# Distances of a message-passing layer from one block-diagonal product, with every engine's order of work rewritten

**Profiler page.** One profiled execution on the slowest core, in us unless ns is written; L12 is line 12 of the kernel. 1 busy time (PEld: TensorE's weight loads), 2 busy tenths in 40 slices (PEclk: granted clock), 3 DMA queues, 4 the chain that ended last, 5 costly groups with the idle time before them and its releaser, 6 DMA issues.

```text
span 1056.1 us, 21972 instructions
## 1 busy us (share of the span) xinstructions
PE 961.8 (91%) x6784; PEld 886.0 (84%) x6784; DVE 893.4 (85%) x3388; ACT 757.8 (72%) x1602; POOL 335.2 (32%) x301
## 2 busy tenths in 40 slices
PE   2589999999989999999989999899998999999984
PEld 1479889889988998888988989888897899989883
DVE  7778988899888999798988899889988898998643
ACT  3367777778867777777777877677886777788752
POOL 3233333333322333332333333233332233333100
PEclk9779999999999999999999999999999999999998
DMA  4000011011101101101110110110110111000000
GB/s 150 21 21 20 13 31 32 21 32 31 32 12 31 31 21 31 32 12 30 31 29 25 31 31 11 33 31 21 31 31 14 30 31 31 21 11 11 11 11 20
DMA packets 53272, 29.04 MB, mean 28 GB/s; under 512 B 2338, under 2 KB 52898, under 8 KB 53026
## 3 DMA queue, kind: packets, MB, share of 16 engines
q1 hardware_dynamic: 53154, 27.55, 8.9%
HBM read 19.15 MB, written 8.39 MB: 26 GB/s over the span
## 4 chain that ended last, share of the span: by engine, by line
PE 53%; DVE 17%; ACT 14%; issue 10%; DVEq 0%; POOL 0%; ACTq 0%
PE bank_a L846 5%; PE bank_conv L851 5%; PE bank_a L840 5%; PE bank_conv L853 4%; PE bank_conv L852 4%; ACT h L390 4%; ACT rz L475 3%; PE bank_c L846 3%; PE bank_hn L846 3%; DVE st L593 2%; PE bank_r L852 2%; PE bank_r L851 2%; DVE zd L742 2%; PE bank_r L853 2%; PE bank_z L851 2%
## 5 line engine op out<-in xcount | busy, mean ns | idle before, releaser
L851 PE MATMUL bank_conv<-c_hi,w_hi 128*128 128x264 f32 (+1 forms) x544 | 164.2, 302 | 10.4 <-ACT pe_sb L485 9.3
L852 PE MATMUL bank_conv<-c_lo,w_hi 128*128 128x264 f32 (+1 forms) x544 | 156.6, 288 | 0.0
L853 PE MATMUL bank_conv<-c_hi,w_lo 128*128 128x264 f32 (+1 forms) x544 | 156.6, 288 | 0.0
L345 POOL TENSOR_TENSOR x2b<-x,b_bc 128x512 f32<-128x512 f32 x32 | 41.3, 1290 | 289.0 <-issue 216.9
L851 PEld LDWEIGHTS bank_conv<-c_hi,w_hi 128*128 128x128 f32 x544 | 103.2, 190 | 16.8 <-ACT pe_sb L485 15.0
L851 PE MATMUL bank_conv<-cs_hi,w_hi 128*128 128x256 f32 x288 | 92.7, 322 | 21.2 <-DVE cs_lo L750 21.2
L852 PEld LDWEIGHTS bank_conv<-c_lo,w_hi 128*128 128x128 f32 x544 | 102.9, 189 | 0.0
L853 PEld LDWEIGHTS bank_conv<-c_hi,w_lo 128*128 128x128 f32 x544 | 102.5, 188 | 0.0
L390 ACT ACTIVATE z<-cc,nmq,q 128x128 f32<-128x128 f32 x64 | 28.1, 486 | 94.4 <-DVE nmq L754 94.4
L372 POOL TENSOR_TENSOR rs<-pin,neg_half 128x4 f32<-128x4 f32 x32 | 32.2, 1008 | 173.4 <-DVE pin L781 173.4
L593 DVE BATCH_NORM_STATS2 st<-x 128x6 f32<-128x128 f32 x384 | 82.8, 278 | 2.2
(11 more groups left out here) (217 smaller groups left out, 3207.7 us busy)
## 6 DMA issues: line engine op xcount, KB each, us to landing
x_in<-in_x SPq DMA_DIRECT2D x32, 256.0 KB, 2.9
adj_in<-in_adj SPq DMA_DIRECT2D x32, 256.0 KB, 3.2
out<-x SPq DMA_DIRECT2D x32, 256.0 KB, 2.3
w_raw<-in_conv_t SPq DMA_DIRECT2D x1, 1088.0 KB
w_raw<-in_ih_t SPq DMA_DIRECT2D x1, 384.0 KB
w_raw<-in_hh_t SPq DMA_DIRECT2D x1, 192.0 KB
b_bc<-in_rows SPq DMA_DIRECT2D x2, 64.0 KB, 2.8
w<-in_w_t SPq DMA_DIRECT2D x1, 64.0 KB, 3.0
```

The costliest lines, as they stand in the source:

```text
L345: nc.gpsimd.tensor_tensor(x2b[:], x2[:], b2_bc[:].unsqueeze(1).broadcast_to([P, G, P]), ALU.add).then_inc(S["x2b_done"], 1)
L851: nc.tensor.matmul(dst, w_hi[:, w], hi, start=start, stop=False)
L852: nc.tensor.matmul(dst, w_hi[:, w], lo, start=False, stop=False)
L853: return nc.tensor.matmul(dst, w_lo[:, w], hi, start=False, stop=stop)
```

**Timings so far.**

- time, median of 3 (lowest to highest): 1057.74 us (1056.87 to 1058.37)
- profiled execution: time, span: 1057.84 us, 1056.1 us
- PE busy, matmuls: 961.8 us (91%), 6784
- DVE busy: 893.4 us (85%), 3388 instructions
- ACT busy: 757.8 us (72%), 1602 instructions
- POOL busy: 335.2 us (32%), 301 instructions
- granted PE clock, mean: 0.981
- chain that ended last: PE 53%, DVE 17%, ACT 14%, issue 10%
- DMA: 28 GB/s

**Computes.**

```python
xc = transpose(h, (0, 2, 1))
c = relu(bn(conv1d(xc, conv1_w, 0)))
x_conv = relu(bn(conv1d(c, conv2_w, 8)) + xc)           # 17 taps
s = h @ w_se.T + b_se                                   # 3 columns
sq = sum(s * s, -1)
dist = sq[:, :, None] + sq[:, None, :] - 2.0 * s @ s.T
A = exp(-dist) * adj
msg = relu(h @ w_msg.T + b_msg)
x_nmp = A @ msg
gi = concat([x_conv, x_nmp]) @ w_ih.T + b_ih;  gh = h @ w_hh.T + b_hh
r, z = sigmoid(gi_r + gh_r), sigmoid(gi_z + gh_z)
n = tanh(gi_n + r * gh_n)
x = x + (1 - z) * n + z * h
```

**Patch.**

`w_se` becomes six more columns of the message weights (plus two for constants), so one float32 product of 136 columns per graph gives messages and `s`, node-major. The message bias and `b_se` are added on VectorE in the same instruction that moves the product out of PSUM. From `s` and the squares, VectorE and ScalarE make split high and low parts in slots of 32 columns per graph (`dl`, `dr`); two transposes turn them, `dlt` and a block-diagonal `drt` are copied out, and one product of 128 x 512 gives the distances of all four graphs. `bank_r` and `bank_b` become one allocation of two banks that the new products use across both. The order of instructions on every engine is new, work of several groups is interleaved in smaller pieces, the pipeline starts its PE part one step earlier and ends its VectorE part one step later, most of the redundant waits are gone, and the constants are loaded in two batches.

```diff
 # PE
-                    split_product(XB[:], W_SE, ht_hi[:, p], ht_lo[:, p], True, True).then_inc(S["se_done"], 1)
...
-                    nc.tensor.matmul(GR[:], ones[:], bm3[:], start=True, stop=True, skip_group_check=True)
-                    for g in range(G):
-                        last = nc.tensor.matmul(GR[:, g], ht[:, p, g], w_raw[:, W_MSG], start=False, stop=True,
-                                                skip_group_check=True)
-                    last.then_inc(S["msg_psum"], 1)
...
-                    per_graph(XB, lambda g: dl[:, g], lambda g: dr[:, g]).then_inc(S["dist_done"], 1)
...
+                    wait(pe, S["ge_done"], k + 1)
+                    wait(pe, S["x4_done"], k)
+                    for g in range(G):
+                        last = nc.tensor.matmul(MSG_S[:, g // 2, g % 2], ht[:, q, g], w_ms, start=True, stop=True)
+                    last.then_inc(S["msg_psum"], 1)
...
+                    nc.tensor.transpose(DLT, flat(dl).bitcast(f32), ident[:]).then_inc(S["l_psum"], 1)
...
+                    nc.tensor.transpose(DRT, flat(dr).bitcast(f32), ident[:]).then_inc(S["r_psum"], 1)
...
+                    nc.tensor.matmul(flat(XB), dlt[:], flat(drt), start=True, stop=True).then_inc(S["dist_done"], 1)
 # ScalarE
-                    nc.scalar.activation(dl[0:32], XB[0:32], ACT.Identity, bias=bse[0:32, 0:1]).then_inc(S["dl_s"], 1)
-                    nc.scalar.activation(dl[32:64], XB[32:64], ACT.Square, bias=bse[32:64, 0:1]).then_inc(S["dl_q"], 1)
...
-                    nc.scalar.activation(dr[64:96], XB[64:96], ACT.Square, bias=bse[64:96, 0:1]).then_inc(S["dr_q"], 1)
...
+                    nc.scalar.activation(pair(dr, 0, 2), both(S_ONE), ACT.Copy).then_inc(S["r_hi_done"], 1)
...
+                    nc.scalar.activation(pair(dl, 0, 1), both(P), ACT.Copy).then_inc(S["l_hi_done"], 1)
...
+                    for g in range(G):
+                        last = nc.scalar.activation(drt[KROWS * g:KROWS * (g + 1), g], DRT[KROWS * g:KROWS * (g + 1)], ACT.Copy)
+                    last.then_inc(S["drt_done"], 1)
 # VectorE
-                    nc.vector.tensor_scalar(dr[0:32], dl[0:32], 2.0, None, ALU.mult).then_inc(S["dr_s"], 1)
...
+                    nc.vector.tensor_tensor(mp[:, :, 0:MS].rearrange("p (b g) c -> p b g c", b=2), MSG_S,
+                                            bms[:].unsqueeze(1).unsqueeze(1).broadcast_to([P, 2, 2, MS]), ALU.add).then_inc(S["mp_done"], 1)
...
+                    nc.vector.scalar_tensor_tensor(s_sq[:], mp[:, :, S_A:S_ONE], -0.5, mp[:, :, S_A:S_ONE], ALU.mult,
+                                                   ALU.mult).then_inc(S["ssq_done"], 1)
...
+                    nc.vector.tensor_reduce(mp[:, :, P:MP:MS - P], s_sq[:].unsqueeze(2).broadcast_to([P, G, 2, S_DIM]), AX.X,
+                                            ALU.add).then_inc(S["sq_done"], 1)
...
+                    nc.vector.tensor_tensor(pair(dl, 2, 1), both(P), pair(dl, 0, 1).bitcast(f32), ALU.subtract).then_inc(S["l_lo_done"], 1)
...
+                    nc.vector.tensor_copy(dlt[:], DLT).then_inc(S["dlt_done"], 1)
...
+                    nc.vector.tensor_tensor(pair(dr, 1, 2), both(S_ONE), pair(dr, 0, 2).bitcast(f32),
+                                            ALU.subtract).then_inc(S["r_lo_done"], 1)
```

More of the change, by code:

```diff
@@ L41 @@
 DEG_EPS = 1e-8
-W_CONV2, W_CONV1, W_MSG, W_SE, W_IH, W_HH = 0, TAPS, TAPS + 1, TAPS + 2, TAPS + 3, TAPS + 9
-W_SUM = TAPS + 12
-NW = W_SUM + O_TAPS
+W_CONV2, W_CONV1, W_IH, W_HH = 0, TAPS, TAPS + 1, TAPS + 7
+W_SUM = TAPS + 10
+N_SPLIT = W_SUM + O_TAPS
+W_MSG, W_SE = N_SPLIT, N_SPLIT + 1
+NW = N_SPLIT + 2
+S_DIM = 3
+S_A, S_ONE, S_B = P + 1, P + 4, P + 5
+MS = S_B + S_DIM
+MP = MS + 1
+SLOT = S_DIM + 2
+KROWS = 32
+N_FIRST, N_CONSTS, N_WEIGHTS = 3, 8, 7
 VECS = ["gamma", "beta", "bn1_g", "bn1_b", "bn1_m", "bn1_v", "bn2_g", "bn2_b", "bn2_m", "bn2_v",
@@ L172, in graph_net @@
         msg = sb("msg", [P, G, P])
-        dl = sb("dl", [96, G, P])
-        dr = sb("dr", [96, G, P])
+        mp = sb("mp", [P, G, MP])
+        s_sq = sb("s_sq", [P, G, S_DIM])
+        dl = sb("dl", [P, G, KROWS], f32r)
+        dr = sb("dr", [P, G, KROWS], f32r)
+        dlt = sb("dlt", [P, P], f32r)
+        drt = sb("drt", [P, G, P], f32r)
         m3 = sb("m3", [P, G, P])
@@ L213, in parity, with inner, mask_cols, pair @@
             return t.rearrange("p g (i two) -> p g i two", two=2)[:, :, :, i]
+        def inner(t):
+            return t[:, :, :, PAD // 2:PAD // 2 + HALF]
+        by_parity = CB.rearrange("p g (i two) -> p g two i", two=2)
+        def mask_cols(g):
+            return mask_sb[:, g * G:(g + 1) * G] if isinstance(g, int) else mask_sb[:, bass.ds(g * G, G)]
+        def pair(t, first, apart):
+            return t[:, :, 0:4 * SLOT].rearrange("p g (i d) -> p g i d", d=SLOT)[:, :, first:first + apart + 1:apart]
+        def both(first):
+            return mp[:, :, first:first + SLOT].unsqueeze(2).broadcast_to([P, G, 2, SLOT])
         names = """
-            loads_weights loads_consts ident_zero ident_made halves_set bn_in bn_pow bn_scale bn_shift
-            weights_hi weights_split se_zero gate_bias pads_set bm_hi bm_r1 bm_mid bm_r2 bm3_made w1_sum
+            loads_weights loads_first loads_consts ident_zero ident_made halves_set bn_in bn_pow bn_scale bn_shift
+            weights_hi weights_split gate_bias se_zero ones_set pads_set w1_sum
             x_loaded_0 x_loaded_1 adj_loaded_0 adj_loaded_1 x_stored_0 x_stored_1
@@ L251, in peeled @@
             def peeled(k):
-                body(k, k // 2, k % 4, *(0 <= k + ahead < NG for ahead in (3, 2, 1, 0, -1)))
-            for k in range(-3, 4):
+                body(k, k // 2, k % 4, {ahead: 1 <= k + ahead <= NG for ahead in range(-3, 6)})
+            always = {ahead: True for ahead in range(-3, 6)}
+            for k in range(-4, 4):
                 peeled(k)
@@ L257, in steps @@
                 for s in range(4):
-                    body(j * 4 + s, j * 2 + s // 2, s, True, True, True, True, True)
-            for k in range(NG - 4, NG + 1):
+                    body(j * 4 + s, j * 2 + s // 2, s, always)
+            for k in range(NG - 4, NG + 4):
                 peeled(k)
@@ L364, in body @@
[L364 to L372, removed]
@@ L373, in body @@
-                if mid:
-                    wait(pool, S["pin3_done"], k + 2)
-                    wait(pool, S["xh3_done"], k + 1)
+                if isinstance(k, int) and k == -1:
+                    constants()
+                if on[2]:
+                    pool.wait_ge(S["pin2_done"], k + 2)
+                    nc.gpsimd.tensor_tensor(rs2[:], pin2[:], neg_half[:, 0:G], ALU.pow).then_inc(S["rs2_done"], 1)
+                if on[1]:
+                    pool.wait_ge(S["pea_done"], k + 1)
+                    nc.gpsimd.tensor_tensor(he[:], parity(ht[:, p], 0), pe_sb[:, 0], ALU.add).then_inc(S["he_done"], 1)
@@ L392, in scaled, with body @@
                 last.then_inc(sem, 1)
-            def body(k, u, s, prep, gcn, mid, conv, gate):
+            def body(k, u, s, on):
                 p, q = s % 2, (s + 1) % 2
-                if mid:
+                if on[0]:
+                    act.wait_ge(S["a3_done"], k)
+                    nc.scalar.activation(xn_hi[:], GI[:], ACT.Copy).then_inc(S["xn_hi_done"], 1)
+                if isinstance(k, int) and k == -1:
+                    act.wait_ge(S["w_sum_made"], 1)
+                    nc.scalar.activation(w_hi[:], w_raw[:, 0:N_SPLIT], ACT.Copy).then_inc(S["weights_hi"], 1)
+                if on[2]:
@@ L405, in body @@
-                if gate:
+                if on[0]:
+                    act.wait_ge(S["cva_done"], k)
                     act.wait_ge(S["cv_done"], k)
-                    wait(act, S["gates_done"], k - 1)
                     nc.scalar.activation(xc_hi[:], cv[:], ACT.Relu).then_inc(S["xc_hi_done"], 1)
-                if mid:
+                if on[2]:
                     act.wait_ge(S["spa_done"], k + 2)
                     nc.scalar.activation(sp_a[:], sp_a[:], ACT.Exp, scale=-1.0).then_inc(S["spe_done"], 1)
+                if on[3]:
+                    act.wait_ge(S["h0t_psum"], k + 3)
+                    nc.scalar.activation(h0t[:], XA[:], ACT.Relu).then_inc(S["h0t_done"], 1)
@@ L412, in body @@
+                if on[2]:
                     act.wait_ge(S["spe_done"], k + 2)
-                    wait(act, S["sp_done"], k + 1)
                     nc.scalar.activation(sp_l[:], sp_a[:], ACT.Ln, bias=1.0).then_inc(S["spl_done"], 1)
[L415 to L418, removed]
+                if on[1]:
+                    act.wait_ge(S["conv1_done"], k + 1)
+                    nc.scalar.activation(inner(c1_hi), by_parity, ACT.Relu, bias=bnb[:, 0:1],
+                                         scale=bns[:, 0:1]).then_inc(S["c1_hi_done"], 1)
@@ L449, in body @@
-                if gate:
-                    act.wait_ge(S["gates_done"], k)
```

(149 more changed lines are left out.)

737 lines of the change are left out of this document (317 added, 420 removed).

**Forecast.** PE was taken to set the pace, with DVE coming level at about 28.5 us a step. Imperfect meshing gave a 29.5 us period, 1.2 us less in 32 steps, 38 us less: 1020 us, 8 in 10 between 990 and 1050.

**Outcome.** Faster: a run takes 5.8% less time than it did.

The changed kernel takes 995.57 us (median of 4 runs, 995.24 to 997.10) against 1057.38 us before: a ratio of 0.942 (95% interval 0.940 to 0.943), 61.8 us less.

A forecast was written before the change was run, and what follows sets the result against it.

The forecast's parts named there:

- TensorE, 96% busy, sets the pace; DVE follows.: Steady part before the change: PE busy 451.6 of 470 us and setting the pace, DVE next with 416.8 us, 89%.
- TensorE loses 1.36 us a step.: PE's steady step: 1.86 us of products taken out, about 0.5 us added, so 1.36 us less, 43 us in all.
- The group of distance products: Four distance products taken from each PE step, priced at about 0.98 us of the 1.86 us removed.
- VectorE gains 1.3 us a step, to 28.5 us, and comes level.: DVE's steady step: new move, small instructions and copy, less dr, add about 1.3 us to 27.2 us, level with PE.
- Finer interleaving lets VectorE go from 89% to some 96% busy.: DVE in steady steps: other work between dependent instructions raises its busy share from 89% to some 96%.
- A period near 29.5 us in place of 30.7 us.: Steady step: imperfect meshing of PE and DVE gives about 29.5 us, 1.2 us less in 32 steps, 38 us less.
- Filling and draining cost what they did.: Both ends of the pipeline: about the same cost, one more partial step standing against the earlier start.
- The rival, VectorE keeping its 11% of idle time, about 1,103 us,: Steady steps: new order doesn't mesh, DVE's 28.5 us become 32.1 us a step, about 1,103 us; chance of slower 0.13.

**Why the prediction was right on the time, and where it was wrong.**

The forecast was 1020 us (990 to 1050), faster with a chance of 0.83. It measured 995.6 us: the direction and the range held, the likeliest value was 24 us too high, and the reason given was in its first step wrong. That the time fell into the range is in part luck: the forecast rested on the cut of TensorE's work, which by itself gave 4 us, and saw the new order only as what keeps VectorE busy.

- **"TensorE, 96% busy, sets the pace; DVE follows."** Wrong, and this is the main finding. With about as much TensorE work taken out of every step of the old order, 1.33 us by the same prices (s by one product of three, no bias product, one distance product of four), the kernel took 1053.1 us against 1056.8 us: 4 us, not 43. The ordinary step stayed at 30.3 us, and the cut turned into waits, mostly for ScalarE (0.3 us a step before, 1.0 us then). A busy share of 96% says that there is little idle time, not that the engine is what the others wait for.
- **Main cause of the 62 us: the new order (with the new distance work of ScalarE and VectorE), with which the cut of TensorE's work counts.** With the old amount of TensorE work put back into the changed kernel (two products made twice, 1.40 us a step, at other places than the cut) it took 1029.0 us, still 28 us less than before; without it 995.6 us, 33 us less again. The same cut in the old order gave 4 us. Of the 33 us, 0.7 us a step lie in the ordinary steps; the rest lies at the turn of the hardware loop and at both ends, and why was not sought. In the new order TensorE's own time does set the pace once it is loaded: it was busy 57.58 of 58.00 us in the run with the work put back. The 28 us hold the whole rest of the change, ScalarE's and VectorE's new distance work with it; how they divide was not run. VectorE's new work is likely a cost in it: about that much work added to the old order cost 16.6 us.
- **"TensorE loses 1.36 us a step."** Mis-sized: by windows of three steps its busy time fell by 1.02 us, from 29.03 to 28.01 us; its idle time fell by another 0.66 us. The group of distance products was priced at 0.98 us, the time of its weight loads; from its start to its follower's (506.12 to 507.01 us) it took 0.89 us. And five products of 512 columns a step now stand directly behind a float32 product, in place of three; those take some 477 ns and the others 395 ns, so finer interleaving seems to have given back up to 0.16 us. No run tried that.
- **"VectorE gains 1.3 us a step, to 28.5 us, and comes level."** Wrong: its busy time stayed at 27.4 us. Each new instruction lasted about what was forecast (0.72 us for the biased move, 0.17 to 0.19 us for the small ones) and the sum of all durations did rise, from 33.6 to 35.5 us a step, but so did the time in which neighbours overlap, from 6.2 to 8.1 us. Small instructions of 0.16 us started 0.07 to 0.08 us apart after the change, and 0.20 us apart where one needed the other's result before. Adding up durations overstated VectorE.
- **"Finer interleaving lets VectorE go from 89% to some 96% busy."** Right: over three steps it went from 90 to 96%, its idle time from 2.96 to 1.25 us a step.
- **"A period near 29.5 us in place of 30.7 us."** Mis-sized: over four steps with the loop's turn it went from 31.2 to 29.1 us. 1.7 us of that are the step itself; the rest is the step at the loop's turn, once 33.2 to 34.5 us and now 30.2 to 30.5 us, which the forecast did not see.
- **"Filling and draining cost what they did."** About right: the first store came 5.9 us later, and the part behind the 27th store, with its five last groups, was 16.2 us shorter, some 8 us of which five steps at 1.7 us make.
- **The rival, VectorE keeping its 11% of idle time, about 1,103 us,** did not come: the idle time fell to 4%. VectorE's work does count in the new order, though: 0.65 us more of it in each step cost 16.9 us, per microsecond about as much as TensorE's (1.40 us a step for 33 us).

What held the old order was sought in four more runs. Cutting the loop that its chain of waits shows (`cs_lo`, an operand of the convolution's last products, made earlier on VectorE, and two squares of ScalarE left out) gave 11.5 us, and TensorE's wait moved from `cs_lo` to `z`, an operand of other products that VectorE's list releases later. Leaving out two VectorE instructions on top gave 3 us; TensorE's cut on top of the loop's, 3 us; but both on top of it, 23 us, to 1021.0 us. The ordinary step went from 30.3 to 29.9 us with the loop cut, stayed there with either further cut, and fell to 29.5 us with both. So there were several loops across TensorE, ScalarE and VectorE, each less than half a microsecond shorter than the last, and what one engine saved became its wait for another. That the new order's are shorter fits its ordinary step of 28.6 us; which single move in it mattered most was not tried and stays open.

**What to carry to other kernels.**

Before pricing a cut, find the loop across engines that closes once a step, and ask whether the cut work lies on it; an engine at 96% busy gave back 4 us of 43 because it didn't. Where fixed orders on several engines make loops of like length, a cut on one engine may pay only together with a cut on another or with a reordering, so they should be judged together. On VectorE price a small instruction by the distance of starts, with and without a dependence on its neighbour, not by its duration.

**What the runs showed of the hardware.**

The same instruction, `cc` (four of 128 x 128, float32, in SBUF), went from 342 to 455 ns on average and `nm` (128 x 4) from 162 to 370 ns. The group of `cc` before, and then the timelines of VectorE and GpSimd of the changed kernel, which show what runs beside them:

```profile
L713 DVE TENSOR_SCALAR cc<-x,mv 128x128 f32<-128x128 f32 x128 | 35.6, 342 | 0.0
```

```profile
570.44 0.83 DVE L670 TENSOR_SCALAR cc<-x,mv 128x128 f32<-128x128 f32 x1
...
577.03 0.40 DVE L729 SCALAR_TENSOR_TENSOR nm<-mv,r0d 128x4 f32<-128x4 f32 x1
```

```profile
570.44 0.75 POOL L399 TENSOR_TENSOR he<-ht,pe_sb 128x256 f32<-128x256 f32 x1 [3.33 <-ACT pe_sb L498]
...
576.66 0.74 POOL L410 TENSOR_TENSOR ho<-ht,pe_sb 128x256 f32<-128x256 f32 x1
```

`he` and `ho` are two additions of GpSimd. `he` runs from 570.44 to 571.19 us; the last of the four `cc` starts with it and takes 0.83 us, the other three take 0.34 to 0.35 us. `nm` ends at 577.43 us, 0.03 us behind the end of `ho` (577.40). The averages hide this split: of the 128 `cc` of the run, 98 take at most 0.35 us and 30 take 0.77 to 0.84 us, each of these beside `he`; 28 of the 32 `nm` meet `ho` and take 401 ns on average, the other four 156 ns. In the kernel before, no `cc` and no `nm` of this kind met `he` or `ho`. The Trainium skill, "SBUF — State Buffer", section "SBUF: two separate sides", says that VectorE and GpSimd share a pair of ports, held by whichever starts first for its whole instruction while the other blocks, when VectorE's instruction has two inputs in SBUF and GpSimd's reads SBUF, or when VectorE runs in a mode that uses both ports. The trace agrees for `nm`, which reads two tensors in SBUF and ends as `ho` does; whether `cc`, which reads one, ran in such a mode no run here shows. No run took the overlap away, so the cause is argued. By durations it costs 4 x 0.11 + 0.21, about 0.65 us a step; on that engine 0.65 us of added work cost 16.9 us.

The step at the loop's turn was longer than the others in every run, by 1.6 to 1.9 us after the change and by 3 to 4 us before, with an idle time of up to 2.7 us on VectorE and 2.1 us on TensorE for which the profile shows no releaser. What it is stays open.
